# 64-row attention of a two-layer kernel: latent rows split by GpSimd, shift rows made behind their maxima, second score chunk last in its slot

## The diff under test

Three parts. From the latent use (2, 1) on, ScalarE copies the two banks whole in 32 bits to an SBUF buffer, lt_full, and GpSimd makes lt_hi and lt_lo from that; the banks are free after ScalarE's copy. The shift rows are prepared by VectorE right behind the last block of their half, and the small uses stand at other slots; the combines go into the slots, one row operation each, and the gathers follow the splits on GpSimd. In a slot TensorE makes the second score chunk after the second block.

```diff
         def small_uses(q, x):
-            return ([("shift", q, 1)] if x == 0 and q > 0 else []) + \
-                   ([("latent", q + 1, 1)] if x == 2 and q + 1 < NG else []) + \
+            return ([("latent", q + 1, 1)] if x == 0 and q + 1 < NG else []) + \
+                   ([("shift", q, 1)] if x == 0 and q > 0 else []) + \
                    ([("output", q - 1)] if x == 3 and q > 0 else []) + \
-                   ([("shift", q + 1, 0)] if x == 5 and q + 1 < NG else []) + \
-                   ([("latent", q + 2, 0)] if x == 10 and q + 2 < NG else [])
+                   ([("shift", q + 1, 0)] if x == 4 and q + 1 < NG else []) + \
+                   ([("latent", q + 2, 0)] if x == 7 and q + 2 < NG else [])
...
+        def pooled(use):
+            return use[0] == "latent" and use[1:] > (2, 0)
...
+        COMBINES = {}
+        for q in range(2, NG):
+            for i in range(2 if q >= NG - 2 else 1):
+                m = 2 * (q - 2) if q <= NG - 2 else 2 * (q - 1)
+                for step, x in enumerate(((1, 2, 3, 5), (8, 9, 10, 11))[i]):
+                    COMBINES[q, x] = (m + 2 * i, step // 2, step % 2)
...
                 if u >= 3:
                     before = ORDER[u - 3]
-                    pe.wait_ge(exp1_done if before[0] == "score" else aux_free, COUNT[before])
+                    pe.wait_ge(exp1_done if before[0] == "score" else lt_copied if pooled(before) else aux_free, COUNT[before])
+
+            def wait_for_latent(q, half, rest):
+                use = ("latent", q, half)
+                if pooled(use):
+                    pe.wait_ge(lt_split, 2 * COUNT[use] - (0 if rest else 1))
+                else:
+                    pe.wait_ge(aux_free, COUNT[use])
...
                 if x in (0, 4) and m == 0:
-                    pe.wait_ge(aux_free, COUNT["latent", q, i // 4])
+                    wait_for_latent(q, i // 4, False)
...
                         values(q - 1, NS - 1)
-                    scores(q, x, 1)
                     if q + 1 < NG:
                         block(q + 1, x, 1)
+                    scores(q, x, 1)
...
+                if pooled(use):
+                    act.wait_ge(lt_made, COUNT[use])
+                    if COUNT[use] > 1:
+                        act.wait_ge(lt_split, 2 * COUNT[use] - 2)
+                    act.activation(lt_full, banks, ACT.Copy).then_inc(lt_copied, 1)
+                    return
...
+            def prepare_shift_at(q, x):
+                if x in (3, NS - 1):
+                    prepare_shift(q, 0 if x == 3 else 1)
...
                 if use[0] == "shift":
-                    prepare_shift(use[1], use[2])
                     copy_shiftT(use[1], use[2])
...
                         block(q + 1, x, 1)
+                        prepare_shift_at(q + 1, x)
...
-                if q >= NG - 2:
-                    share = (NT - 2 * (NG - 4)) // 2
-                    for m in range(NT - share * (NG - q), NT - share * (NG - 1 - q), 2):
-                        combine(dve, 1, m, 0, 2)
-                elif q >= 2:
-                    combine(dve, 1, 2 * (q - 2), 0, 2)
+                    if (q, x) in COMBINES:
+                        m, part, t = COMBINES[q, x]
+                        if part == 0:
+                            first_row(m + t, t)
+                        else:
+                            second_row(m + t, t)
...
+        def attention1_pool(pool):
+            def split(q, half):
+                n = COUNT["latent", q, half]
+                pool.wait_ge(lt_copied, n)
+                pool.tensor_copy(lt_hi[:, q % 2, half, :, :], lt_full).then_inc(lt_split, 1)
+                pool.wait_ge(lt_split, 2 * n - 1)
+                pool.tensor_tensor(lt_lo[:, q % 2, half, :, :], lt_full, lt_hi[:, q % 2, half, :, :],
+                                   ALU.subtract).then_inc(lt_split, 1)
+            for q in range(1, NG):
+                for x in range(NS):
+                    for use in small_uses(q, x):
+                        if use[0] == "latent":
+                            split(use[1], use[2])
+                    if x == 5 and q == NG - 2:
+                        gather_pool(pool, 1, 2 * (q - 2) + 2, 2 * (q - 2) + 4)
+                    if x == 5 and q == NG - 1:
+                        gather_pool(pool, 1, NT - 2, NT)
+                    if x == NS - 1 and q < NG - 1:
+                        n = 2 * (q - 1) if q < NG - 2 else 2 * q
+                        gather_pool(pool, 1, n, n + 2)
```

More of the change, by code:

```diff
@@ L187, in two_layers @@
         y_fixed, yT, o_tmp = [carve(2 * 4 * P).rearrange("p (k i c) -> p k i c", k=2, i=4) for _ in range(3)]
+        lt_full = carve(2 * 512).rearrange("p (m t) -> p m t", m=2)
         at[0] = 0
@@ L346, in route_pool, with gather_pool @@
                 moe_pool(pool)
[L347 to L350, removed]
+                gather_pool(pool, 0, 0, NT)
+        def gather_pool(pool, l, first, end):
+            s = L[l]
+            if first == 0:
+                pool.wait_ge(zeroed[1], 16)
+                for k in range(2):
+                    pool.wait_ge(s["ye_stored"][k], 16 * ((NTILE + 1 - k) // 2))
+            for n in range(first, end):
                 buffers = len(s["gathered"])
@@ L1010, in two_layers @@
         (x_att1, aux_full, aux_free, lt_hi_done, score_done, exp1_done, pv1_done, oT_ready, max_ready, y_done, y_ready,
-         y_t, yT_ready, o_done, chain1, hm_ready, const1, passed_pe) = (
+         y_t, yT_ready, o_done, chain1, hm_ready, const1, passed_pe, lt_made, lt_copied, lt_split) = (
             S(n) for n in ("x_att1 aux_full aux_free lt_hi_done score_done exp1_done pv1_done oT_ready max_ready y_done "
-                           "y_ready y_t yT_ready o_done chain1 hm_ready const1 passed_pe").split())
+                           "y_ready y_t yT_ready o_done chain1 hm_ready const1 passed_pe "
+                           "lt_made lt_copied lt_split").split())
         shift_loaded = [S("shift_loaded0"), S("shift_loaded1")]
@@ L1034, in all_uses @@
                 for x in range(NS):
[L1035 to L1038, removed]
+                    yield "score", q, x, 0
+                    if q + 1 < NG:
+                        yield "block", q + 1, x, 0
+                        yield "block", q + 1, x, 1
+                    yield "score", q, x, 1
                     yield from small_uses(q, x)
@@ L1042, in two_layers @@
         PLACE, COUNT, ORDER = {}, {}, []
-        n_scores = n_aux = 0
+        n_scores = n_aux = n_pooled = 0
+        def pooled(use):
+            return use[0] == "latent" and use[1:] > (2, 0)
         for use in all_uses():
@@ L1049, in two_layers @@
                 COUNT[use] = n_scores
+            elif pooled(use):
+                n_pooled += 1
+                COUNT[use] = n_pooled
             else:
@@ L1086, in head_matrices_dve @@
             assert c[0] == HEAD_LINKS
+        COMBINES = {}
[4 more added lines that the diff above has]
+                    COMBINES[q, x] = (m + 2 * i, step // 2, step % 2)
+        assert sorted(m + t for m, part, t in COMBINES.values() if part) == list(range(NT))
         CONSTANTS = 8
@@ L1135, in latent_heads @@
                     mm = pe.matmul(PS[:, first + m, :], heads_hi[:, two_heads], lat_lo[:, cols], start=False, stop=True)
-                mm.then_inc(aux_full, 1)
+                mm.then_inc(lt_made if pooled(use) else aux_full, 1)
             def block(q, x, m):
@@ L1174, in scores @@
                 if x in (0, 4) and m == 0:
-                    pe.wait_ge(aux_free, COUNT["latent", q, c])
+                    wait_for_latent(q, c, True)
                     pe.wait_ge(shift_loaded[c], 32 * (q + 1))
@@ L1292, in latent_hi @@
                 use = ("latent", q, half)
+                _, banks = banks_of(use)
+                if pooled(use):
[4 more added lines that the diff above has]
+                    return
                 act.wait_ge(aux_full, COUNT[use])
-                _, banks = banks_of(use)
                 act.activation(lt_hi[:, q % 2, half, :, :], banks, ACT.Copy).then_inc(lt_hi_done, 1)
@@ L1358, in two_layers @@
         LATENTS = [use for use in ORDER if use[0] == "latent"]
+        POOLED = [use for use in LATENTS if pooled(use)]
         def attention1_dve(dve):
@@ L1409, in outputs, with first_row, second_row @@
                     o4[:, :, :, 0:HD], rden1[:].unsqueeze(3).to_broadcast([P, TB, HG, HD]), ALU.mult).then_inc(aux_free, 1)
+            def first_row(n, b):
+                dve.wait_ge(L[1]["gathered"][b], 32 * (n // 2 + 1))
+                dve.scalar_tensor_tensor(out=X[:, n:n + 1, :], in0=gat[:, 2 * b:2 * b + 1, :], scalar=w_top[1][0][:, n:n + 1],
+                                         in1=X[:, n:n + 1, :], op0=ALU.mult, op1=ALU.add).then_inc(L[1]["half_sum"], 1)
+            def second_row(n, b):
+                dve.wait_ge(L[1]["half_sum"], n + 1)
```

(5 more changed lines are left out.)

## The program it belongs to

```python
latent = jnp.einsum('btc,rc->btr', hidden_states, basis_w)
core_sym = 0.5 * (core + core.T)
centered = head_residual - head_residual.mean(axis=0, keepdims=True)
head_mats = core_sym[None] / float(H) + centered
lt = jnp.einsum('btr,hrs->bhts', latent, head_mats)
att = jnp.einsum('bhts,bus->bhtu', lt, latent) * (1.0 / math.sqrt(R))
att = jax.nn.softmax(jnp.where(causal[None, None], att, -inf), axis=-1)
y = att @ v
...
x = x + _L1_attn_ref(xn, ...) + _L1_ffn_ref(xn, ...)
```

## Baseline

| | before |
|---|---|
| median of three runs | 1438.79 us (1437.48 to 1440.51) |
| profiled execution, its own time | 1437.26 us |
| its span | 1435.5 us |
| TensorE matmul busy | 1180.5 us (82%) |
| TensorE weight loads busy | 694.3 us (48%) |
| VectorE busy | 909.3 us (63%) |
| ScalarE busy | 708.5 us (49%) |
| GpSimd busy | 336.8 us (23%) |
| chain that ended last | TensorE 58%, issue 11%, VectorE 11%, GpSimd 10%, ScalarE 7% |

### One profiled run, no edit

How to read it: one execution, slowest core, us unless ns; L and a number is a source line. 1 busy time by engine, 2 the same in 40 slices (tenths; PEclk the granted TensorE clock), 3 DMA queues, 4 the chain that set the end, 5 groups by cost and what they waited for, 6 DMA issues and landing times.

```text
span 1435.5 us, 33471 instructions
## 1 busy us (share of the span) xinstructions
PE 1180.5 (82%) x11723; PEld 694.3 (48%) x11724; DVE 909.3 (63%) x1772; ACT 708.5 (49%) x1343; POOL 336.8 (23%) x343
## 2 busy tenths in 40 slices
PE   5677799998976467799989888888888888888877
PEld 4455577775654222467653344333343333433335
DVE  6844587784758876566665666666666666666623
ACT  4455366665434215455554544554445454455444
POOL 1077544443772077200000011101111011110030
PEclk9889999999997658899999999999999999999988
DMA  9422121211111014122210000000000000000002
GB/s 297 200 92 92 47 58 55 58 55 32 48 49 47 4 51 135 50 61 62 61 46 5 2 9 9 9 2 9 9 10 9 2 9 9 9 9 2 9 24 59
DMA packets 66260, 64.80 MB, mean 45 GB/s; under 512 B 11984, under 2 KB 57624, under 8 KB 66032
## 3 DMA queue, kind: packets, MB, share of 16 engines
q1 hardware_dynamic: 55632, 37.16, 8.7%
q0 software_dynamic: 10528, 26.23, 5.6%
HBM read 33.86 MB, written 29.23 MB: 44 GB/s over the span
## 4 chain that ended last, share of the span: by engine, by line
PE 58%; issue 11%; DVE 11%; POOL 10%; ACT 7%; DMA 2%; DVEq 1%; SPq 0%; ACTq 0%; POOLq 0%
PE PS L1184 16%; PE PS L501 9%; POOL slots_in L342 9%; PE PS L1206 9%; PE PS L1150 4%; PE PS L524 4%; ACT arena L1304 3%; PE PS L512 3%; DVE arena L1365 2%; ACT arena L1295 2%; PE PS L526 2%; PE PS L489 1%; PE PS L1217 1%; DVE maxima L1374 1%; PE PS L1190 1%
## 5 line engine op out<-in xcount | busy, mean ns | idle before, releaser
L1374 DVE TENSOR_REDUCE maxima<-PS 128x2 f32<-128x1024 f32 (+3 forms) x384 | 365.6, 957 | 186.0 <-PE PS L1156 111.8
L1304 ACT ACTIVATE arena<-PS 128x1024 f32<-128x1024 f32 (+3 forms) x384 | 308.9, 810 | 336.7 <-PE PS L1190 211.5
L1184 PE MATMUL PS<-arena 64*128 64x512 f16 (+3 forms) x2304 | 257.5, 330 | 40.7 <-DVE arena L1365 40.0
L355 POOL DMA_INDIRECT gat<-slots_out,slot x64 | 60.4, 944 | 748.6 <-DVE X L1003 570.2
L1184 PEld LDWEIGHTS PS<-arena 64*128 64x128 f16 x2304 | 85.2, 95 | 224.4 <-issue 91.9
L1206 PE MATMUL PS<-arena 128*32 128x512 f32 (+3 forms) x1536 | 166.2, 505 | 3.3 <-ACT arena L1304 3.3
L501 PE MATMUL PS<-weights,xeT 128*128 x852 | 164.4, 330 | 4.2 <-issue 0.7
L342 POOL DMA_INDIRECT slots_in<-XN,slot x128 | 131.2, 1025 | 146.4 <-DVE slot L861 100.5
L1150 PE MATMUL PS<-arena 64*128 64x512 f16 (+3 forms) x768 | 130.9, 339 | 29.6 <-DVE arena L1365 15.6
L1184 PE MATMUL PS<-arena,shift_unit 64*128 64x512 f16 (+3 forms) x768 | 127.0, 327 | 0.0
L524 PE MATMUL PS<-weights,arena 103*128 (+1 forms) x497 | 98.5, 274 | 8.1 <-DVE ye L955 7.1
(11 more groups left out here) (175 smaller groups left out, 1833.6 us busy)
## 6 DMA issues: line engine op xcount, KB each, us to landing
slots_in<-gat POOLq DMA_DIRECT2D x2, 4608.0 KB, 21.2
xe<-slots_in SPq DMA_DIRECT2D x142, 64.0 KB, 1.8
slots_out<-ye SPq DMA_DIRECT2D x142, 64.0 KB, 1.5
arena<-in_w_in SPq DMA_DIRECT2D x4, 816.0 KB
arena<-in_b_in SPq DMA_DIRECT2D x1, 3264.0 KB, 18.4
arena<-in_w SPq DMA_DIRECT2D x4, 704.0 KB, 4.1
X<-in_x SPq DMA_DIRECT2D x4, 512.0 KB, 6.4
slots_in<-XN,slot POOLq DMA_INDIRECT x128
```

The lines of the kernel that those rows point to most:

```text
L355: pool.indirect_dma_start(out=gathered_rows[l][:, 2 * (n % buffers) + c, :], out_offset=None, in_=slots_out[l], in_offset=bass.IndirectOff ...
L1184: mm = pe.matmul(PS[:, first + half, 0:width], left[rows, keys] if n < 3 else left[rows, :], right[rows, q % 2, c, m, queries], start=(n = ...
L1304: act.activation(prob1[:, x % 2, 2 * m:2 * m + 2, 0:width], banks[:, :, 0:width], ACT.Exp, scale=RANK ** -0.5).then_inc(exp1_done, 1)
L1374: dve.tensor_reduce(maxima1[:, q % 2, :, m, column], banks[:, :, 0:width], AX.X, ALU.max).then_inc(aux_free, 1)
```

## Timing with the edit

The edit saved 4.8% of the run time.

The changed kernel takes 1369.64 us (1369.04 to 1371.32, four runs), beside 1438.57 us for the one before on the same chip: 68.9 us less, ratio 0.9521, 95% interval 0.9505 to 0.9538.

The account below looks back on a forecast made before the run. TensorE was taken to set the pace in the second attention, interrupted by two waits totalling 85.8 us; less 12 and 5 us of new waits, about 69 us off 1438.8 gives 1370 us; predicted 1371 us, range 1354 to 1391 us.

Parts of the forecast that it names:

- The turn of the shift rows: Second attention: TensorE's 53.3 us of waits for VectorE's maxima and shift rows go nearly whole with rows made early.
- The subtraction leaves the release of the banks: After each latent use, a score chunk no longer waits for VectorE's 1.22 us subtraction: 32.5 us in 26 waits.
- The order of the second chunk: In a slot, distance between a chunk and the product needing it stays about as it was: given nothing.
- The longest wait, 7.2 us: Longest shift wait, put down to combines waiting for gathers on VectorE at a group's end; spreading them stops that.
- New waits: Latent and shift use adjacent at slot 0: 0.8 us, over 15 groups 12 us; some 5 us elsewhere.
- GpSimd takes 2.6 us for each half of the split: After each latent, 2.6 us per half, within about 9 us before its first reader, so TensorE should not see it.
- The rival, GpSimd late at each latent: Split 3.2 us late at some 27 latents, through shared SBUF or queued gathers: 1456 us; slower given chance 0.04.

## Afterwards

### Why the prediction was right

The prediction was 1371 us, between 1354 and 1391 us; 1369.6 us was measured. The main cause of the 69 us is that TensorE's waits in the groups of the second attention went from 87.7 us to 21.2 us, which is 66 us, while it made the same matmuls: a group takes 39.95 us instead of 44.45 us.

- *The turn of the shift rows, 53.3 us of waits, goes nearly whole.* It did, in the trace after there is none. But the prediction gave it to the early rows, and they don't deserve all of it. With them late again and all else changed the kernel took 1373.0 us, with the old slot order alone 1370.0 us, with both 1384.9 us, and with the old slots as well 1411.2 us. Three parts of the change (early rows, slot order, slots) cover this wait, and any two are nearly enough: with the old slots and the split back on VectorE, but early rows and the new order, no wait at the turn came back. Whether one alone would do was not run.
- *The subtraction leaves the release of the banks, 32.5 us.* Gone too. With the subtraction back on VectorE, at the new slots, the kernel took 1386.2 us, 16.5 us more (23.7 us in the traces from the first turn behind the second expert stage to the end), with 13 waits and not 26, but of 1.75 us each. The other latent use of a group is covered at slot 7 by a chunk, a block and a product with or without GpSimd. With the old slots back too both waits of a group came back and the kernel took 1389.0 us, 19.4 us more than the changed one (27.6 us in the traces). So split and slots share this wait, and undoing both costs less than 32.5 us, as TensorE's wait for ScalarE's copy goes in exchange. How much is the slots' own is not shown, as they alone were not undone.
- *The order of the second chunk: nothing.* This step failed as a reason, though not in the sum. With it alone undone the kernel lost 0.3 us. Behind late shift rows it is worth 11.9 us (1373.0 to 1384.9), since it puts a chunk between the last block and the turn.
- *The longest wait, 7.2 us, comes from the combines behind gathers.* So it was: in the trace before VectorE waits 3.76 and 2.22 us for gathered rows in it. With the combines alone back at the group's end the kernel took 1374.1 us, 4.4 us more, with one stop of 4.1 us in the same place. The prediction priced this stop by its length alone; in the kernel before the clock was low around its end as well (see the last paragraph here).
- *New waits, 12 us at slot 0 and 5 us elsewhere.* Measured: 21.2 us in all. The term for slot 0 was too large (0.49 us at the block, 6.4 us in 13 groups), that for elsewhere too small (14.8 us, in waits of at most 0.4 us: the product for its exponential 7.2 us, chunks for VectorE's maxima 4.6 us and for an exponential 3.0 us).
- *GpSimd takes 2.6 us for each half of the split, unseen by TensorE.* Unseen it was: no wait of TensorE from 790 to 1340 us names GpSimd. The size was too large: 1.04 us for the cast and 2.13 us for the subtraction. The cast has one input, and 408 columns with two inputs at 1.05 us were a poor model for it. The Trainium skill (GPSIMD Engine Reference, 4.1 Engine selection) puts one-input operations at "roughly line-rate" and two-input ones at about twice VectorE's time. The trace agrees on the first (1.04 us for 1,024 columns, where VectorE's maximum over as many took 1.22 us) and gives 2.13 against 1.22 us, 1.7 times, for this subtraction, where VectorE read one input from PSUM.
- *The rival, GpSimd late at each latent, 1456 us.* It did not happen: both halves are ready 4.3 us behind the start of ScalarE's copy, several slots ahead of their reader. What the two engines cost each other fell on VectorE: its additions of gathered rows took 0.71 us each instead of 0.34 us where they met GpSimd's subtraction, 13 times, and GpSimd's subtraction took 2.13 us in each of its 27 times.

The sum came out well also by luck: from the first turn behind the second expert stage to the end the kernel gained 74.0 us in the traces, more than the 69 us predicted, and 8.0 us were lost ahead of it in code that both kernels share.

Of the clock the prediction said nothing, and 6.2 of the 74.0 us are matmuls that took less time, most of it from the clock: TensorE's matmuls from that turn on took 577.55 us before and 571.36 us after, 4.2 us of the difference behind the last turn, and before the granted clock was 0.50 and 0.60 in the 10 us around the end of the 7.2 us stop (1375 to 1385 us). It mattered more in one experiment. With late shift rows, the old slot order and the old slots, where both turns of a group wait 1.7 to 1.9 us, the granted clock came down to 0.50 in eight places. Time multiplied by the part of the clock that was not granted adds up to 13.6 us there (missing clock). The Trainium skill (TensorE: Matmul & The Clock Gate, Part 1) gives the two states of this clock as 1.2 and 2.4 GHz. Windows of one microsecond around one of these places agree, 0.50 and 1.00, with a mixed value only at the edges.

### What to carry to other kernels

Two changes that each hide the same wait look worthless when they are undone one at a time (here early shift rows and the slot order, 3.4 and 0.3 us, together 15.3 us), so undo them together before one of them is called useless. When a use of a buffer makes an engine wait, there are three levers: shorten what releases it, make its input earlier, or move it to where independent work of that engine lies behind it; before adding an engine to shorten the release, look whether a wider slot would do (it did for one latent use of two). When two kernels differ by a few microseconds, compare a piece that repeats, such as one group, and not only the whole time: here the time ahead of the attention moved by up to 12 us between kernels whose code is nearly the same there (first turn behind the second expert stage at 747.6 to 759.3 us). A wait of an in-order engine for a transfer, as VectorE's for gathered rows, should be priced at what stands behind it in that engine's queue.

### What the runs showed of the hardware

- A short pause can cost more than itself. In the kernel with late shift rows, old slot order and old slots, after a stop of 1.87 us that ended at 840.61 us, TensorE's granted clock was 0.50 up to 845 us. From 780 to 1360 us such falls stood behind eight of its thirteen stops of 1.87 us, 13.6 us of missing clock in all, and behind none of its thirteen stops of 1.66 us. The other five of 1.87 us, as that at 884.28 us, and the thirteen of 1.87 to 1.91 us in the kernel before (797 to 1331 us) were followed by no fall. What decides it stays open.
- In the kernel before the granted clock was 0.87 from 1370 to 1375 us, within the stop of 7.2 us, then 0.50 (1375 to 1380 us) and 0.60 (1380 to 1385 us), and 1.00 from 1385 to 1390 us. With the combines alone put back, the stop of 4.1 us was followed by 0.69 (1320 to 1325 us).
- Code that no edit touched took different times in different kernels: the wait of TensorE for the first expert tile of the first layer was 4.7 to 6.0 us in six of the traces and 9.8 to 13.4 us in four, after among these. In the latter GpSimd's row scatters ahead of it took 1083 to 1132 ns on the mean (90 to 180 us), against 1043 to 1059 ns in the six others. The cause was not looked for.
- GpSimd's cast and subtraction did not slow VectorE's maxima, which read PSUM: over 1,024 columns and the narrower forms one took 955 ns on the mean before and 953 ns after. They did slow VectorE's additions of gathered rows, which read two tiles in SBUF. All 13 that ran beside GpSimd's subtraction (1041.25 to 1043.38 us in the group shown) took about 0.71 us, and the other 19 of that line 0.34 us. With the subtraction alone put back on VectorE all 32 took 0.34 us (343 ns on the mean). TensorE's waits for VectorE's maxima were 4.6 us in both kernels (790 to 1340 us). From the changed one:

```profile
1042.82 0.71 DVE L1456 SCALAR_TENSOR_TENSOR X<-gat,w_top,X 128x128 f32<-128x128 f32 x1
...
1045.35 0.34 DVE L1456 SCALAR_TENSOR_TENSOR X<-gat,w_top,X 128x128 f32<-128x128 f32 x1
```
